# Batch norm coefficients computed inside the stages that use them, and the last layer's row norms and scatters taken by pairs of groups

## The chip, the cores and the metric

The kernel runs on one core of a Trainium2 chip. The core has five engines that are ordered against each other by semaphores alone: TensorE (PE in the profile; its weight loads are PEld), VectorE (DVE), ScalarE (ACT), GpSimd (POOL) and SyncE (SP). 16 DMA engines move data; transfers are issued here by SP (plain ones) and by POOL (indirect ones: a row gather or a row scatter by a column of indices). The metric is the device time of one execution in microseconds.

## The reference, cut to what matters

Four graph layers work on x of 10000 nodes by 512 features with 5000 edges; each is followed by a residual and a row norm. The second and the last layer contain a batch norm, that is a mean and a variance of every feature over all nodes, and these are what the change touches:

```
x = layernorm(x + L0(x))                      # two products, edge sums
# second layer ("sage"):
h = mean_agg @ W_l.T + b_l + x @ W_r.T
h = (h - mean0(h)) * rsqrt(var0(h) + eps) * gamma + beta
x = layernorm(x + relu(h) + x)
x = layernorm(x + L2(x))                      # two attention convolutions
# last layer ("gcn"):
h = segment_sum(norm * (x @ W.T)[row]) + b
h = (h - mean0(h)) * rsqrt(var0(h) + eps) * gamma + beta
x = layernorm(x + gelu(h) + x)
```

## The kernel before

The nodes are padded to 10240 and cut into 20 groups of 512 rows; a group is four subtiles of 128 rows. The program is a list of stages. `Kernel.run` (L303 to L318) writes each stage's part for each engine, and after every stage each engine drains and waits until all five have done so: a barrier. Inside a stage the order on each engine is the order of the code, and the engines wait for each other by semaphores.

A batch norm takes two steps. The product stage (`sage_stage`, `gcn_stage`) leaves h with the features on the partitions and collects `bn_stats`. Then `norm_coefficients_stage` (L2269), a stage of its own, turns them into a scale and a shift per feature: four aggregations on DVE (L2281), an addition and a power of -1/2 on POOL (L2293, L2295), three small operations on DVE (L2284 to L2288). The stage behind it takes `bn_scale` and `bn_shift` as operands of an activation.

For "sage" that is `batch_norm_stage`. SP loads h of the first two groups, POOL gathers the eight subtiles of the nodes' own rows of these groups (`own_rows`, L1885), ACT applies the norm and the relu (L2493), PE turns the result to rows, DVE adds the residual (L2454, which waits for all four own-row subtiles of the group), takes the row statistics and finishes the row norm, and the rows go on through a transposing DMA into PE products with the next layer's weights.

For the last layer it is `output_stage`. h is held in SBUF. For each group ACT applies norm and gelu (L3705, four operations), PE turns it (L3726), DVE adds the residual per subtile (L3694) and takes the row statistics (`moments_of`: `bn_stats` L1847, `settle` L1849, `bn_aggr` L1850) and the negated means (L3699). POOL makes 1/sigma (L1856, L1859) and the shift (L3677) of four columns, one per subtile, ACT applies both (L3716), and POOL scatters the four subtiles to `out` (L3665). The scatters of group g-1 stand behind the arithmetic of group g on POOL:

```
            norm.pool(pool, i, u)
            ...
            nc.gpsimd.tensor_tensor(shift[:, u, :], shift[:, u, :], norm.power[:, u, :], ALU.mult).then_inc(shifted.sem, 1)
            if g:
                store(g - 1)
        store(G - 1)
```

SP loads x of group g+4 when group g has taken its residual. `settle` (L127) is a semaphore increment in an instruction of its own, which carries the wait for the `bn_stats` ahead of it; nobody waits for that semaphore.

Of the kernel before, what the change touches and what calls it, by code (L numbers as in the profile page):

```python
# [13 lines left out]
P = 128  # L14
# [4 lines left out]
S = 4  # L19
# [2248 lines left out]

def norm_coefficients_stage(kn, gamma, beta, scale=1.0):  # L2269

    nc, take = kn.nc, kn.sig.take
    mem = ExitStack()
    mv = kn.buffer(mem, "c_mv", [P, 4, 2], F32)
    rstd = kn.buffer(mem, "c_rstd", [P, 4], F32)
    neg = kn.buffer(mem, "c_neg", [P, 4], F32)
    steps = take("coef_steps", 9)

    def vector(dve):
        v = nc.vector
        for m in range(4):  # L2280
            v.bn_aggr(mv[:, m, :], kn.bn_stats[:, m, :]).then_inc(steps.sem, 1)  # L2281

        dve.wait_ge(steps.sem, steps.at(6))
        v.tensor_tensor(kn.bn_scale[:], rstd[:], kn.vec[:, gamma:gamma + 4], ALU.mult).then_inc(steps.sem, 1)  # L2284
        dve.wait_ge(steps.sem, steps.at(7))
        v.tensor_tensor(neg[:], mv[:, :, 0], kn.bn_scale[:], ALU.mult).then_inc(steps.sem, 1)
        dve.wait_ge(steps.sem, steps.at(8))
        v.tensor_tensor(kn.bn_shift[:], kn.vec[:, beta:beta + 4], neg[:], ALU.subtract).then_inc(steps.sem, 1)  # L2288

    def gpsimd(pool):  # L2290
        g = nc.gpsimd
        pool.wait_ge(steps.sem, steps.at(4))
        g.tensor_scalar(rstd[:], mv[:, :, 1], EPS * scale * scale, None, ALU.add).then_inc(steps.sem, 1)  # L2293
        pool.wait_ge(steps.sem, steps.at(5))
        g.tensor_tensor(rstd[:], rstd[:], kn.minus_half[:, 0:1].broadcast_to([P, 4]), ALU.pow).then_inc(steps.sem, 1)  # L2295

    mem.close()
    return {"vector": vector, "gpsimd": gpsimd}


def batch_norm_stage(kn, layer):
# [17 lines left out]
    if sage:  # L2319
# [91 lines left out]
    def gpsimd(pool):  # L2411
        def bias(i, u):

            pool.wait_ge(lo_done.sem, lo_done.at((i * 2 + u) * S + S))
            nc.gpsimd.tensor_tensor(o[u][:], o[u][:], kn.fc_b[:].unsqueeze(1).broadcast_to([P, S, D]), ALU.add)\
                .then_inc(biased[u].sem, 1)

        def load_own(g):
            i, u = divmod(g, 2)
            pool.wait_ge(y_done[u].sem, y_done[u].at(i * S))  # L2420
            for s in range(S):
                own_rows(kn, pool, x[u][:, s, :], g, s, x_in[u])


        sides = [(kn.src_by, kn.src_at_i), (kn.dst_by, kn.dst_at_i)]
        ends = [(out, at, t) for t in range(d.tiles) for out, at in sides]
        per = -(-len(ends) // G)
        load_own(0)
        load_own(1)
        for g in range(G):  # L2430
            norm.pool(pool, *divmod(g, 2))
            if g + 2 < G:
                load_own(g + 2)
            bias(*divmod(g, 2))
            for out, at, t in ends[g * per:(g + 1) * per]:
                look_up(kn, pool, out, at, t, found)
        pool.wait_ge(found.sem, found.at(16 * 2 * d.tiles))
        nc.gpsimd.tensor_copy(kn.src_i[:], kn.src_by[:, :, 1]).then_inc(negated.sem, 1)
        nc.gpsimd.tensor_scalar(kn.dst_logits_i[:], kn.dst_by[:, :, 1], float(GAT_ROW // LOGITS), None, ALU.mult)\
            .then_inc(negated.sem, 1)  # L2440
        pool.wait_ge(negated.sem, negated.at(2))
        nc.gpsimd.tensor_scalar(kn.src_dinv_neg[:], kn.src_by[:, :, 0], -1.0, None, ALU.mult).then_inc(negated.sem, 1)
        pool.wait_ge(negated.sem, negated.at(3))

    def vector(dve):
# [31 lines left out]
        def group_alone(i, u, last):  # L2477
# [11 lines left out]
    def scalar(act):  # L2489
# [1132 lines left out]
def output_stage(kn, held):  # L3622


    nc, d, dram, take = kn.nc, kn.d, kn.dram, kn.sig.take
    G = d.groups
    B = 4
# [33 lines left out]
    def gpsimd(pool):  # L3661
# [7 lines left out]

        for g in range(G):  # L3670
            i, u = divmod(g, 2)
            if g >= 2:
                pool.wait_ge(rows_out.sem, rows_out.at((g - 1) * S))
            norm.pool(pool, i, u)
            pool.wait_ge(norm.rstd.sem, norm.rstd.at(g * 2 + 2))
            pool.wait_ge(negated.sem, negated.at(g + 1))
            nc.gpsimd.tensor_tensor(shift[:, u, :], shift[:, u, :], norm.power[:, u, :], ALU.mult).then_inc(shifted.sem, 1)  # L3677
            if g:
                store(g - 1)
        store(G - 1)  # L3680
# [3 lines left out]
    def vector(dve):  # L3684
        v = nc.vector
        for g in range(G):
            i, u = divmod(g, 2)
            b = g % B
            dve.wait_ge(x_in[b].sem, x_in[b].at(16 * (g // B + 1)))
            if g >= 2:  # L3690
                dve.wait_ge(rows_out.sem, rows_out.at((g - 1) * S))
            for s in range(S):
# [3 lines left out]
                dve.wait_ge(y_done.sem, y_done.at(g * S + s + 1))  # L3696
                norm.moments_of(dve, x[g][:, s, :], s, i, u)
            dve.wait_ge(norm.seen.sem, norm.seen.at((g + 1) * 2 * S))
            v.tensor_scalar(shift[:, u, :], norm.moments[:, u, :, 0], -1.0, None, ALU.mult).then_inc(negated.sem, 1)  # L3699

    def scalar(act):
        def apply(g):
            for m in range(4):
                own = held.rows[g][m]
                act.activation(own, own, ACT.Gelu, scale=kn.bn_scale[:, m:m + 1],  # L3705
                               bias=kn.bn_shift[:, m:m + 1]).then_inc(f_done.sem, 1)

        apply(0)
        apply(1)
        for g in range(G):  # L3710
            u = g % 2
            if g + 2 < G:
                apply(g + 2)
            act.wait_ge(shifted.sem, shifted.at(g + 1))
            for s in range(S):
                act.activation(x[g][:, s, :], x[g][:, s, :], ACT.Identity, scale=norm.power[:, u, s:s + 1],  # L3716
                               bias=shift[:, u, s:s + 1]).then_inc(rows_out.sem, 1)

# [15 lines left out]
def graph_layers_kernel(nc, nodes, edges, io):  # L3734
# [16 lines left out]
    with ExitStack() as ctx:  # L3751
# [89 lines left out]
```

## Time and profile before

| | us |
|---|---|
| median of 3 runs | 3812.99 (3811.76 to 3815.6) |
| the profiled execution, its own time | 3817.86 |
| its span, from the first to the last instruction | 3816.0 |
| coefficients of "sage", from the first aggregation to the next stage's first load | 1128.23 to 1132.88 |
| coefficients of the last layer, from the first aggregation to the first gelu | 3644.39 to 3648.96 |
| output stage, from its first load to its last scatter issued | 3648.95 to 3806.85 |

Times inside a profile are counted from the start of the span. The profiled execution is 4.87 us longer than the median of the runs, and 1.86 us of its time lie outside its span. In the rows below, a number in brackets is the idle time of the engine just before an instruction, with what ended it; a row with "x4" stands for four equal instructions in sequence, from the first one's start to the last one's end.

### The profile page before, as it was taken

What the parts mean: (1) busy time and instruction counts of PE and PEld (TensorE: products, weight loads), DVE (VectorE), ACT (ScalarE), POOL (GpSimd) and SP (SyncE); (2) the same over time, 40 slices, a digit from 0 to 9 for tenths busy, and PEclk for the clock granted to TensorE, in tenths of its full rate; (3) what the DMA queues carried; (4) which work ended last, traced back from release to release, by engine and by line L of the source; (5) the groups of instructions that cost most, each with busy time, mean ns of one, the idle gap of its engine ahead of it and who ended that gap; (6) DMA issues with size and microseconds to landing.
All of it is one profiled execution on the core that took longest, in us unless ns stands there. A gap on an engine that the chain in (4) does not pass through costs nothing. (4 is left out here: it accounts for less than half of the span.)

```text
span 3816.0 us, 54506 instructions
## 1 busy us (share of the span) xinstructions
PE 3332.8 (87%) x18968; PEld 2029.2 (53%) x18968; DVE 1998.9 (52%) x3718; ACT 1430.8 (37%) x2551; POOL 1638.7 (43%) x1419
## 2 busy tenths in 40 slices
PE   4669998989988999979998899998989599897953
PEld 3224443445645766657775566665655355453543
DVE  7347776754545444244442643402766488433676
ACT  1323332443324444333332333323544244253366
POOL 3347775323547666322111432312544466322346
PEclk7789999989989999989999999998999799998975
DMA  2667774655659989698884989844775577366466
GB/s 82 202 174 197 201 196 122 222 163 182 213 193 252 284 270 274 198 233 224 223 217 139 259 210 207 199 109 157 223 240 183 214 258 259 138 214 172 144 216 225
DMA packets 601425, 771.73 MB, mean 202 GB/s; under 512 B 382934, under 2 KB 383190, under 8 KB 599200
## 3 DMA queue, kind: packets, MB, share of 16 engines
q1 hardware_dynamic: 525344, 535.62, 47.5%
q0 software_dynamic: 75904, 233.90, 21.4%
q8 instruction: 93, 1.52, 0.2%
q14 instruction: 84, 0.69, 0.1%
HBM read 420.55 MB, written 263.75 MB: 179 GB/s over the span
## 5 line engine op out<-in xcount | busy, mean ns | idle before, releaser
L351 PE MATMUL bank<-w_lo,t_r_hi 128*128 128x344 f16 (+1 forms) x2560 | 839.1, 328 | 0.0
L352 PE MATMUL bank<-w_hi,t_r_hi 128*128 128x344 f16 (+1 forms) x2560 | 838.8, 328 | 0.0
L350 PE MATMUL bank<-w_hi,w_lo 128*128 128x344 f16 (+1 forms) x2240 | 717.0, 320 | 47.2 <-DMA w_lo<-g_row_lo 31.3
L351 PE MATMUL bank<-w_lo,w_hi 128*128 128x344 f16 (+1 forms) x1280 | 420.3, 328 | 0.0
L352 PE MATMUL bank<-w_hi 128*128 128x344 f16 (+1 forms) x1280 | 420.0, 328 | 0.0
L350 PE MATMUL bank<-w_hi 128*128 128x344 f16 (+1 forms) x1216 | 396.8, 326 | 22.9 <-DMA w_hi<-t_row_lo 19.4
L352 PEld LDWEIGHTS bank<-w_hi,t_r_hi 128*128 128x128 f16 x2560 | 251.4, 98 | 169.6 <-issue 1.7
L351 PEld LDWEIGHTS bank<-w_lo,t_r_hi 128*128 128x128 f16 x2560 | 251.4, 98 | 160.9 <-issue 1.3
L350 PEld LDWEIGHTS bank<-w_hi,w_lo 128*128 128x128 f16 x2240 | 219.9, 98 | 178.9 <-issue 42.8
L1438 POOL DMA_INDIRECT a_own<-h,edge_tables x80 | 82.2, 1028 | 533.8 <-PE bank L1700 388.0
L350 PE MATMUL bank<-l_z_hi,w_lo 128*128 128x512 f16 x640 | 245.1, 383 | 1.4 <-DVE l_z_lo L3562 1.4
L2875 DVE SCALAR_TENSOR_TENSOR t_z<-w_lo,t_z 128x256 f32<-128x256 f32 x192 | 139.5, 784 | 203.2 <-DMA w_lo<-h 200.7
L351 PE MATMUL bank<-l_z_lo,w_hi 128*128 128x512 f16 x640 | 245.1, 383 | 0.0
L352 PE MATMUL bank<-l_z_hi,w_hi 128*128 128x512 f16 x640 | 244.9, 383 | 0.0
L2849 POOL TENSOR_TENSOR t_row_lo<-t_r,t_row_hi 128x1024 f16<-128x1024 f32 x48 | 105.7, 2203 | 281.9 <-ACT t_row_hi L2896 281.8
L2515 ACT ACTIVATE b_wide<-bank 128x344 f32<-128x344 f32 x240 | 109.0, 456 | 252.6 <-PE bank L352 251.3
L1700 PE MATMUL bank<-a_rows,a_lhs 128*128 128x256 f32 x640 | 158.0, 391 | 23.9 <-DVE a_lhs L1521 23.9
L350 PEld LDWEIGHTS bank<-w_hi 128*128 128x128 f16 x1216 | 119.8, 99 | 96.9 <-issue 21.4
L352 PEld LDWEIGHTS bank<-w_hi 128*128 128x128 f16 x1280 | 125.9, 98 | 85.1 <-issue 0.8
L351 PEld LDWEIGHTS bank<-w_lo,w_hi 128*128 128x128 f16 x1280 | 125.8, 98 | 84.0 <-issue 0.7
L1878 POOL DMA_INDIRECT t_z<-sum_gat,slot_i x96 | 99.9, 1040 | 116.9 <-SPq L317 91.2
L1700 PEld LDWEIGHTS bank<-a_rows,a_lhs 128*128 128x128 f32 x640 | 121.8, 195 | 47.7 <-DVE a_lhs L1521 28.8
(413 smaller groups left out, 6889.3 us busy)
## 6 DMA issues: line engine op xcount, KB each, us to landing
w_lo<-h SPq DMA_DIRECT2D x154, 512.0 KB, 6.3
h<-b_wide SPq DMA_DIRECT2D x80, 516.0 KB, 3.4
h<-w_hi SPq DMA_DIRECT2D x80, 516.0 KB, 2.9
sum_gat<-a_out SPq DMA_DIRECT2D x80, 514.0 KB
sum<-e_out SPq DMA_DIRECT2D x80, 256.0 KB
g_x<-in_x SPq DMA_DIRECT2D x20, 1024.0 KB, 5.4
x<-g_y SPq DMA_DIRECT2D x20, 1024.0 KB, 5.0
h<-l_h SPq DMA_DIRECT2D x20, 1024.0 KB, 6.1
```

Source lines behind the costliest of these rows:

```text
L350: pe.matmul(out, s_lo, m_hi, start=(k == 0), stop=False)
L351: pe.matmul(out, s_hi, m_lo, start=False, stop=False)
L352: mm = pe.matmul(out, s_hi, m_hi, start=False, stop=last)
L1438: pool.indirect_dma_start(self.own[w][:], None, self.logits_dram, bass.IndirectOffsetOnAxis(ap=kn.dst_logits_i[:, t:t + 1], axis=0), bound ...
L1700: ins = pe.matmul(self.total[h // 2][:, (h % 2) * C:(h % 2 + 1) * C], self.lhs[:, h, :], self.rows[w][:, LOGITS + h * C:LOGITS + (h + 1) * ...
L1878: pool.indirect_dma_start(out, None, sums, bass.IndirectOffsetOnAxis(ap=kn.slot_i[:, g * S + s:g * S + s + 1], axis=0), bounds_check=kn.d. ...
L2515: act.activation(wide[s][:, n * THIRD:(n + 1) * THIRD], mm[n], ACT.Copy, scale=UNSCALE)\
L2849: nc.gpsimd.tensor_tensor(row_lo[:, s, :], r_f[s % 2][:], row_hi[:, s, :], ALU.subtract)\
L2875: ins = v.scalar_tensor_tensor(out=z[u][:, s, cols], in0=hrow[:, s, cols], scalar=z[u][:, s, HC + h:HC + h + 1], in1=z[u][:, s, cols], op0 ...
```

## The change

The coefficients are no longer a stage. `norm_coefficients` returns the parts for DVE and POOL and the semaphore that counts its nine steps; the stage that takes the coefficients writes these parts into its own programs. Two barriers, with the drains of all engines, go. ACT waits for the ninth step ahead of its first activation. The small buffers move into a table that is no longer in use (`place_i`). In the batch norm stage POOL issues two of the first group's own-row gathers ahead of its coefficient operations and the rest behind them.

In the output stage the row norms go by pairs of groups: POOL works on eight columns at a time, then scatters the eight subtiles of the pair before; ACT does the eight gelus of the next pair and then the eight row norms of this one; DVE writes the negated means once per pair. `settle` is no longer there.

```
-def norm_coefficients_stage(kn, gamma, beta, scale=1.0):
+def norm_coefficients(kn, gamma, beta, scale=1.0):
-    mem = ExitStack()
-    mv = kn.buffer(mem, "c_mv", [P, 4, 2], F32)
...
+    room = kn.place_i[:, 0:16].bitcast(F32)
...
-    return {"vector": vector, "gpsimd": gpsimd}
+    return steps, vector, gpsimd
 def batch_norm_stage(kn, layer):
...
-        load_own(0)
+        load_own(0, range(0, 2))
+        coef_gpsimd(pool)
+        load_own(0, range(2, S))
         load_own(1)
...
+        coef_vector(dve)
         if sage:
             in_pairs(dve, G, group)
...
+        act.wait_ge(coef.sem, coef.at(9))
         if sage:
             apply(0, 0)
 def output_stage(kn, held):
...
+        coef_gpsimd(pool)
+        for j in range(H):
+            q = j % 2
+            if j >= 2:
+                pool.wait_ge(rows_out.sem, rows_out.at((j - 1) * 2 * S))
+            pool.wait_ge(seen.sem, seen.at((j + 1) * 4 * S))
+            nc.gpsimd.tensor_tensor(power[:, q, :], moments[:, q, :, 1], kn.eps[:, 0:1].broadcast_to([P, 2 * S]), ALU.add)\
...
+            nc.gpsimd.tensor_tensor(power[:, q, :], power[:, q, :], kn.minus_half[:, 0:1].broadcast_to([P, 2 * S]), ALU.pow)\
...
+            nc.gpsimd.tensor_tensor(shift[:, q, :], shift[:, q, :], power[:, q, :], ALU.mult).then_inc(shifted.sem, 1)
+            if j:
+                store(j * 2 - 2)
+                store(j * 2 - 1)
+        store(G - 2)
         store(G - 1)
...
+        coef_vector(dve)
         for g in range(G):
...
-                norm.moments_of(dve, x[g][:, s, :], s, i, u)
...
+                v.bn_stats(stats[:, u, s, :], x[g][:, s, :]).then_inc(seen.sem, 1)
+                dve.wait_ge(seen.sem, seen.at(g * (2 * S) + 2 * s + 1))
+                v.bn_aggr(moments[:, q, u * S + s, :], stats[:, u, s, :]).then_inc(seen.sem, 1)
+            if u == 1:
+                dve.wait_ge(seen.sem, seen.at((g + 1) * 2 * S))
+                v.tensor_scalar(shift[:, q, :], moments[:, q, :, 0], -1.0, None, ALU.mult).then_inc(negated.sem, 1)
...
+        act.wait_ge(coef.sem, coef.at(9))
         apply(0)
         apply(1)
-        for g in range(G):
...
+        for j in range(H):
+            for g in (j * 2 + 2, j * 2 + 3):
+                if g < G:
+                    apply(g)
+            act.wait_ge(shifted.sem, shifted.at(j + 1))
+            for n in range(2 * S):
...
-        kn.add(norm_coefficients_stage(kn, V_SAGE_G, V_SAGE_BETA, 1.0 / UNSCALE))
...
-            kn.add(norm_coefficients_stage(kn, V_GCN_G, V_GCN_BETA))
```

What stands on POOL at the start of the batch norm stage before the change (`c_mv`, `c_rstd`: the coefficients' buffers; `b_x`: own rows; in brackets the semaphores that a row waits for, `meet` being the barrier's):

```order
L2293 TENSOR_SCALAR c_rstd<-c_mv 128x4 [waits negated,coef_steps,meet]
L2295 TENSOR_TENSOR c_rstd<-c_rstd,minus_half 128x4 [waits coef_steps]
L1885 DMA b_x_124<-x,place_at_i 128x512 [waits y_done_0,meet]
L1885 DMA b_x_124<-x,place_at_i 128x512 x3
L1885 DMA b_x_125<-x,place_at_i 128x512 [waits y_done_1]
L1885 DMA b_x_125<-x,place_at_i 128x512 x3
```

And in the changed program, where the coefficients lie in `place_i`:

```order
L1885 DMA b_x_121<-x,place_at_i 128x512 [waits negated,y_done_0,meet]
L1885 DMA b_x_121<-x,place_at_i 128x512
L2295 TENSOR_SCALAR place_i<-place_i 128x4 [waits coef_steps]
L2297 TENSOR_TENSOR place_i<-place_i,minus_half 128x4 [waits coef_steps]
L1885 DMA b_x_121<-x,place_at_i 128x512 [waits y_done_0]
L1885 DMA b_x_121<-x,place_at_i 128x512
L1885 DMA b_x_122<-x,place_at_i 128x512 [waits y_done_1]
L1885 DMA b_x_122<-x,place_at_i 128x512 x3
```

Two gathers moved ahead of the two coefficient operations, and the second barrier's wait is gone.

What stands on ACT at the start of the output stage before (the last activation of `gcn_stage`, the load of the table that holds the gelu, the first gelus):

```order
L3592 ACTIVATE l_x_228<-bank,vec 128x512 [waits mid] x4
L3705 ACT_TABLE_LOAD [waits meet]
L3705 ACTIVATE w_hi<-w_hi,bn_shift,bn_scale 128x512 [waits meet]
L3705 ACTIVATE w_hi<-w_hi,bn_shift,bn_scale 128x512 x11
L3716 ACTIVATE o_x_258<-o_x_258,o_shift,n_power 128x512 [waits shift_done]
```

And in the changed program:

```order
L3598 ACTIVATE l_x_225<-bank,vec 128x512 [waits mid] x4
L3729 ACT_TABLE_LOAD [waits coef_steps]
L3729 ACTIVATE w_hi<-w_hi,bn_shift,bn_scale 128x512 [waits meet]
L3729 ACTIVATE w_hi<-w_hi,bn_shift,bn_scale 128x512 x15
L3742 ACTIVATE o_x_252<-o_x_252,o_shift,o_power 128x512 [waits shift_done]
```

Before, the table load stands ahead of the wait for the barrier that ends the coefficients; now it stands behind the wait for the coefficients' semaphore.

What stands on POOL in the output stage for two successive groups before:

```order
L1856 TENSOR_TENSOR n_power<-n_moments,eps 128x4 [waits n_seen,rows_out0]
L1859 TENSOR_TENSOR n_power<-n_power,minus_half 128x4 [waits n_rstd]
L3677 TENSOR_TENSOR o_shift<-o_shift,n_power 128x4 [waits negated,n_rstd]
L3665 DMA out<-o_x_259,place_at_i 10240x512 [waits rows_out0]
L3665 DMA out<-o_x_259,place_at_i 10240x512 x3
```

And for a pair in the changed program:

```order
L3688 TENSOR_TENSOR o_power<-o_moments,eps 128x8 [waits n_seen]
L3691 TENSOR_TENSOR o_power<-o_power,minus_half 128x8 [waits n_rstd]
L3695 TENSOR_TENSOR o_shift<-o_shift,o_power 128x8 [waits negated,n_rstd]
L3677 DMA out<-o_x_252,place_at_i 10240x512 [waits rows_out0]
L3677 DMA out<-o_x_252,place_at_i 10240x512 x3
L3677 DMA out<-o_x_253,place_at_i 10240x512 [waits rows_out0]
L3677 DMA out<-o_x_253,place_at_i 10240x512 x3
```

Three operations and four scatters per group have become three operations of twice the columns and eight scatters per pair.

## Rows read from the trace of the kernel before

**Rows 1.** The page: busy time of each engine over the span, share, instructions.

```profile
PE 3332.8 (87%) x18968; PEld 2029.2 (53%) x18968; DVE 1998.9 (52%) x3718; ACT 1430.8 (37%) x2551; POOL 1638.7 (43%) x1419
```

**Rows 2.** Windows: stretch, length, busy us of five engines, TensorE clock, DMA share, GB/s.

```profile
1200.00:1300.00 100.00, 100.00 (x704) 69.54 (x702) 48.10 (x95) 44.67 (x88) 66.14 (x53) 1.00 0.93 276
3700.00:3720.00 20.00, 9.92 (x45) 8.82 (x44) 17.86 (x39) 16.14 (x24) 15.44 (x21) 0.50 0.93 302
```

**Rows 3.** Timeline by engine, "sage" coefficients and the batch norm's start: start, us, instruction.

```profile
1128.23 2.36 DVE L2281 BATCH_NORM_AGGREGATE c_mv<-bn_stats 128x2 f32<-128x120 f32 x4 [3.79 <-SPq L317]
...
1143.59 0.69 DVE L2454 SCALAR_TENSOR_TENSOR b_y<-b_x,bank 128x512 f32<-128x512 f32 x1 [10.88 <-DMA b_x<-x,place_at_i]
...
1138.04 2.92 ACT L2493 ACTIVATE b_h<-b_h,bn_shift,bn_scale 128x512 f32<-128x512 f32 x4 [14.80 <-DMA b_h<-h]
...
1133.55 1.16 POOL L1885 DMA_INDIRECT b_x<-x,place_at_i  x1 [1.42 <-DVEq L317]
...
1137.62 1.00 POOL L1885 DMA_INDIRECT b_x<-x,place_at_i  x1 [0.30 <-issue]
...
1132.88 17.66 SPq L2353 DMA_DIRECT2D b_h<-h  x4
```

**Rows 4.** Windows of the same columns, with POOL and DVE work on own rows only.

```profile
1138.00:1142.00 4.00, 0.00 (x0) 3.08 (x4) 0.50 1.04 392
```

**Rows 5.** Timeline by engine, the output stage's start.

```profile
3654.50 0.69 DVE L3694 SCALAR_TENSOR_TENSOR o_x<-o_x,bank 128x512 f32<-128x512 f32 x1 [5.62 <-DMA o_x<-x]
3655.22 0.69 DVE L1847 BATCH_NORM_STATS2 n_stats<-o_x 128x6 f32<-128x512 f32 x1
3656.06 0.18 DVE L1850 BATCH_NORM_AGGREGATE n_moments<-n_stats 128x2 f32<-128x6 f32 x1
3656.16 0.65 DVE L3694 SCALAR_TENSOR_TENSOR o_x<-o_x,bank 128x512 f32<-128x512 f32 x1
...
3661.16 0.17 DVE L3699 TENSOR_SCALAR o_shift<-n_moments 128x4 f32<-128x4 f32 x1
3661.25 0.69 DVE L3694 SCALAR_TENSOR_TENSOR o_x<-o_x,bank 128x512 f32<-128x512 f32 x1
...
3644.41 1.28 ACT L3705 ACT_TABLE_LOAD   x1 [0.65 <-PEq L317]
3648.96 8.57 ACT L3705 ACTIVATE w_hi<-w_hi,bn_shift,bn_scale 128x512 f32<-128x512 f32 x12 [3.27 <-DVEq L317]
...
3651.99 5.12 PE L3726 MATMUL bank<-ident,w_hi 128*128 128x128 f32 x32 [8.95 <-ACT w_hi L3705]
```

**Rows 6.** Timeline of POOL, one group of the output stage.

```profile
3703.24 0.22 POOL L1856 TENSOR_TENSOR n_power<-n_moments,eps 128x4 f32<-128x4 f32 x1
3703.53 1.04 POOL L1859 TENSOR_TENSOR n_power<-n_power,minus_half 128x4 f32<-128x4 f32 x1
...
3705.39 1.04 POOL L3665 DMA_INDIRECT out<-w_hi,place_at_i  x1 [0.54 <-issue]
...
3709.28 0.98 POOL L3665 DMA_INDIRECT out<-w_hi,place_at_i  x1 [0.31 <-issue]
3710.26 0.23 POOL L1856 TENSOR_TENSOR n_power<-n_moments,eps 128x4 f32<-128x4 f32 x1
```

**Rows 7.** Timeline of POOL, the last group's arithmetic and the last scatter.

```profile
3794.70 0.23 POOL L1856 TENSOR_TENSOR n_power<-n_moments,eps 128x4 f32<-128x4 f32 x1
...
3805.88 0.97 POOL L3665 DMA_INDIRECT out<-o_x,place_at_i  x1 [0.30 <-issue]
```

**Rows 8.** Timeline of ACT, the kernel's first table load.

```profile
22.44 1.28 ACT L590 ACT_TABLE_LOAD   x1 [22.44 <-DMA fc_b<-in_fc_b]
23.73 0.21 ACT L590 ACTIVATE vec_scaled<-vec 128x4 f32<-128x4 f32 x1
```

**Rows 9.** Source line L130, `settle`: ns min/median/max, first and last start.

```profile
L130 DVEq EVENT_SEMAPHORE  x320: 21/21/21, 245.0 to 3791.7; - x160
```

**Rows 10.** Source line L2177, POOL's power on 40 columns: ns min/median/max.

```profile
L2177 POOL TENSOR_TENSOR edge_tables<-edge_tables,minus_half x1: 6800/6800/6800, 1099.7 to 1099.7; 128x40 f32<-128x40 f32 x1
```

More of the change, by code:

```diff
@@ L2292, in gpsimd @@
         pool.wait_ge(steps.sem, steps.at(4))
-        g.tensor_scalar(rstd[:], mv[:, :, 1], EPS * scale * scale, None, ALU.add).then_inc(steps.sem, 1)
+        g.tensor_scalar(rstd, mv[:, :, 1], EPS * scale * scale, None, ALU.add).then_inc(steps.sem, 1)
         pool.wait_ge(steps.sem, steps.at(5))
-        g.tensor_tensor(rstd[:], rstd[:], kn.minus_half[:, 0:1].broadcast_to([P, 4]), ALU.pow).then_inc(steps.sem, 1)
-    mem.close()
-    return {"vector": vector, "gpsimd": gpsimd}
+        g.tensor_tensor(rstd, rstd, kn.minus_half[:, 0:1].broadcast_to([P, 4]), ALU.pow).then_inc(steps.sem, 1)
+    return steps, vector, gpsimd
 def batch_norm_stage(kn, layer):
@@ L2416, in bias, with load_own @@
                 .then_inc(biased[u].sem, 1)
-        def load_own(g):
+        def load_own(g, subtiles=range(S)):
             i, u = divmod(g, 2)
             pool.wait_ge(y_done[u].sem, y_done[u].at(i * S))
-            for s in range(S):
+            for s in subtiles:
                 own_rows(kn, pool, x[u][:, s, :], g, s, x_in[u])
@@ L3625, in output_stage @@
     nc, d, dram, take = kn.nc, kn.d, kn.dram, kn.sig.take
-    G = d.groups
+    G, H = d.groups, d.groups // 2
     B = 4
@@ L3631, in output_stage @@
     assert len(x) >= G
-    shift = kn.buffer(mem, "o_shift", [P, 2, S], F32)
-    norm = Norm(kn, mem)
+    stats = kn.buffer(mem, "o_stats", [P, 2, S, 6], F32)
+    moments = kn.buffer(mem, "o_moments", [P, 2, 2 * S, 2], F32)
+    power = kn.buffer(mem, "o_power", [P, 2, 2 * S], F32)
+    shift = kn.buffer(mem, "o_shift", [P, 2, 2 * S], F32)
+    coef, coef_vector, coef_gpsimd = norm_coefficients(kn, V_GCN_G, V_GCN_BETA)
     tp = [kn.bank[0:4], kn.bank[4:8]]
@@ L3639, in output_stage @@
     y_done = take("y_done_0", S * G)
-    negated = take("negated", G)
-    shifted = take("shift_done", G)
+    seen = take("n_seen", 2 * S * G)
+    powered = take("n_rstd", 2 * H)
+    negated = take("negated", H)
+    shifted = take("shift_done", H)
     rows_out = take("rows_out0", S * G)
@@ L3668, in store @@
                     .then_inc((first_stored if g < B else stored).sem, 16)
-        for g in range(G):
[L3671 to L3679, printed above, removed]
+        coef_gpsimd(pool)
[5 more added lines that the diff above has]
+            nc.gpsimd.tensor_tensor(power[:, q, :], moments[:, q, :, 1], kn.eps[:, 0:1].broadcast_to([P, 2 * S]), ALU.add)\
+                .then_inc(powered.sem, 1)
+            pool.wait_ge(powered.sem, powered.at(j * 2 + 1))
+            nc.gpsimd.tensor_tensor(power[:, q, :], power[:, q, :], kn.minus_half[:, 0:1].broadcast_to([P, 2 * S]), ALU.pow)\
+                .then_inc(powered.sem, 1)
+            pool.wait_ge(powered.sem, powered.at(j * 2 + 2))
+            pool.wait_ge(negated.sem, negated.at(j + 1))
+            nc.gpsimd.tensor_tensor(shift[:, q, :], shift[:, q, :], power[:, q, :], ALU.mult).then_inc(shifted.sem, 1)
[3 more added lines that the diff above has]
+        store(G - 2)
         store(G - 1)
@@ L3685, in vector @@
         v = nc.vector
+        coef_vector(dve)
         for g in range(G):
[L3687 to L3688 removed]
+            j, u = divmod(g, 2)
+            b, q = g % B, j % 2
             dve.wait_ge(x_in[b].sem, x_in[b].at(16 * (g // B + 1)))
[L3690 to L3691 removed]
+            if j >= 2:
+                dve.wait_ge(rows_out.sem, rows_out.at((j - 1) * 2 * S))
             for s in range(S):
@@ L3706, in apply @@
                                bias=kn.bn_shift[:, m:m + 1]).then_inc(f_done.sem, 1)
+        act.wait_ge(coef.sem, coef.at(9))
         apply(0)
         apply(1)
[L3710 to L3717, printed above, removed]
+        for j in range(H):
[4 more added lines that the diff above has]
+            for n in range(2 * S):
+                g, s = j * 2 + n // S, n % S
+                act.activation(x[g][:, s, :], x[g][:, s, :], ACT.Identity, scale=power[:, j % 2, n:n + 1],
+                               bias=shift[:, j % 2, n:n + 1]).then_inc(rows_out.sem, 1)
     def tensor(pe):
```

13 lines of the change are left out of this document (6 added, 7 removed).

## The prediction

> **What bounds the kernel now.** I read the page first: PE is busy 87% of the span [rows 1]. But the change touches two short places, so their stages decide, and I read windows and timelines there. In the batch norm stage of "sage" PE is busy without a gap from 1200 us on [rows 2], so that stage lasts as long as its PE work and its start count; anything that brings the first product forward shifts the whole stage. Its start [rows 3]: the aggregations begin at 1128.23, the barrier behind the coefficients opens for SP's first load of h at 1132.88, the load lands at 1138.04 (5.16 us), and DVE begins at 1143.59, after 10.88 us of waiting for own rows gathered by POOL, whose fourth gather was issued at 1137.62. The DMA engines are full meanwhile, 392 GB/s [rows 4].
>
> The output stage is not PE's: in 20 us PE is busy 9.9, DVE 17.9, ACT 16.1 and POOL 15.4 [rows 2], and these numbers don't name the bound, since the scatters' issue gaps count as idle. The timeline does. DVE needs 3661.25 - 3654.50 = 6.75 us per group [rows 5], POOL 3710.26 - 3703.24 = 7.02, with no idle time but "issue" [rows 6]. So POOL paces the stage: the last group's arithmetic starts at 3794.70 and its last scatter at 3805.88 [rows 7].
>
> **The change, part by part.** All times are those of the profiled execution.
>
> "Sage" start. Without the second barrier SP issues at 1128.23 what it issued at 1132.88: 4.65 us earlier, landing near 1133.4. POOL starts its first gather 0.67 after SP, as before (1133.55 against 1132.88), so at 1128.9; the next follows at 1130.4 (the later ones are 1.30 apart) and ends at 1131.4. The aggregations end at 1130.59, so the coefficients on POOL are held 0.6 to 0.8 us by the two gathers. From the aggregations' end to SP's load were 2.29 us, barrier included; the coefficients are then ready near 1133.4, level with h. That addition is hidden by the load; without that cover it would cost the 0.8. Gathers three and four follow the power (which ends near 1132.8) by 0.54, the gap that stands ahead of the first DMA behind arithmetic [rows 6]: 1133.35 and 1134.65, against 1137.62 for the fourth, 2.97 earlier. The second group's gathers, queued behind them, also come 2.97 earlier and are wanted only after DVE's first group. DVE waits for all four. If the fourth takes the same 5.97 us to DVE's start, the gain is 2.97; if the bytes decide, as the full DMA engines [rows 4] say, all traffic begins 4.65 earlier and the gain is 4.65. I take 4.2, nearer to the bytes.
>
> Start of the output stage. The coefficients begin as before, and SP's loads of x come 4.6 us earlier, which takes away DVE's 5.62 us wait [rows 5]. It does not bring DVE forward by as much, because something else is late next: the table load. It took 1.28 us at 3644.41, under the coefficients; the order shows it now behind the wait for them. The coefficients are ready at 3648.96 as before, so the first gelu moves from 3648.96 to 3650.25, PE from 3651.99 to 3653.3, and the first subtile needs four transposes: 0.64 us at 5.12/32 each, up to 0.9. DVE begins at about 3654.2 instead of 3654.50: 0.3 us of gain. The kernel's first table load is followed by its activation 0.01 us after its end [rows 8], so 1.29 is the price. The Trainium skill's "ScalarE: Activation LUTs" (What ACT_TABLE_LOAD costs) counts 1.28 us for the load and 1.38 for a drain, 2.66 per switch; by that the sum would come out 1.4 us later, and the trace does not agree.
>
> DVE's pace. Between `bn_stats` and `bn_aggr` stand 0.15 us (3655.22 + 0.69 to 3656.06) where `settle` sits; behind the residual, with the wait on the instruction itself, 0.03 [rows 5]. `settle` itself takes 0.021 [rows 9]. So a subtile gets shorter by 0.02 to 0.12; I take 0.12, since the two gaps stand in the same loop. Its parts are 0.72, 0.84 and 0.10 from start to start, 1.66 for a group's first subtile, whose residual takes 0.69, and 1.62 for the others (0.65): 6.52 in all, and 0.23 of the group's 6.75 go around L3699, which now comes once per pair. A pair: 8 x 1.50 + 0.08 + 0.23 = 12.3, taken as 12.35 (13.15 with 0.02).
>
> POOL's pace. In a group [rows 6] the first scatter starts 2.15 us after the addition, the fourth 3.89 later, the next addition 0.98 after that. The power on 4 columns takes 1.04, on 40 columns 6.80 [rows 10], so 0.16 per column and 1.68 on 8. Bounds: 1.04, if small ones cost the same, and 2.08, if it doubles. The two other operations take 0.2; twice that is their upper bound, and I add nothing. Scatters are 1.28 apart (the last eight, of two groups, too: they run from 2.15 after 3794.70 to 3805.88 [rows 7]). A pair: 2.15 + 0.64 + 7 x 1.28 + 0.98 = 12.75, with a little for waits 12.8 (12.1 to 13.2), against 2 x 7.02 = 14.04.
>
> ACT has 16 activations of 0.71 (8.57/12 [rows 5]) per pair, 11.4 us, and gives no bound. But it now does eight row norms before it returns to gelus: from POOL's start of a pair 2.3 to the shift, 5.7 of row norms, 2.9 of gelus, 0.9 of transposes, 11.8 in all, and then DVE's 12.35: 24.2 from one pair to the next but one, where POOL needs 25.6. That leaves over 1 us of cover; a POOL pair under 12.1 would lay it bare.
>
> What pairs cost. POOL can scatter only when the second pair's statistics are done: 3654.2 + 2 x 12.35 + 0.2 = 3679.1. Eight more periods give 3679.1 + 8 x 12.8 = 3781.5 for the last pair's arithmetic, and behind it still stand 16 scatters, where before eight stood: 2.15 + 0.64 + 15 x 1.28 = 22.0. The last scatter starts at 3803.5 instead of 3805.88, 2.4 us earlier. So of 9 x 1.24 us saved on POOL most goes into the longer filling and emptying.
>
> **Sum.** 4.2 + 2.4 = 6.6 us. The profiled execution (3817.86) would come to 3811.3; it is 4.87 above the median of the runs, and the median, 3812.99, to 3806.4, which is 0.17% faster. About 0.2%, 7.6 us, is what a measurement of this kernel can tell from no change, so the likeliest verdict is no difference that can be told, with the sign of a gain.
>
> **The rivals.**
>
> (a) The gap at `settle` does not go. Then DVE needs 8 x 1.62 + 0.31 = 13.3 per pair and becomes the bound: its tenth pair ends at 3654.2 + 133 + 0.2 = 3787.4, the last scatter starts at 3809.4, 3.5 later than before, and 4.2 - 3.5 leaves 3812.3. Against it stand the two gaps [rows 5]; for it, that the instruction itself has only 0.021 us [rows 9]. The Trainium skill's "VectorE: DVE Perf Modes" (Rules for kernel authors) says of chained DVE operations to minimise their count and not the semaphores, which would make this the outcome.
>
> (b) The power on 8 columns costs what 4 cost. POOL's pair is then 12.1, DVE's 12.35 the bound: the last arithmetic at 3777.9, the last scatter at 3799.3, 6.6 earlier; the median at 3802.2. For it speaks only that small operations have a fixed part; the slope to 40 columns speaks against.
>
> (c) On the other side: the DMA engines, not POOL, pace the mixed stream. A pair moves two loads of 1 MB and as much in scatters, 4.19 MB; in 12.8 us that is 328 GB/s, where the stage now runs 302 with the engines 93% busy [rows 2]. If bursts of eight scatters beside the loads leave it at 298, a pair keeps 14.06, the last scatter comes at 3679.1 + 8 x 14.06 + 22.0 = 3813.6, and the median goes to 3816.5. It decides from 13.6 us per pair (slower at all) and 14.6 (by 0.2%, 287 GB/s). Against it: 392 GB/s were moved with loads and gathers mixed [rows 4], and POOL's rows show no wait on a DMA.
>
> (d) The removed barrier at "sage" does nothing for the first product, because something behind DVE's start sets it: 2.4 alone remain, 3810.6. Against: the 10.88 us wait stands at the head of the chain.
>
> **How the numbers follow.** The main case gets 0.62, (a) 0.11, (b) 0.15, (c) 0.07, (d) 0.05. The main case's own range, from the bounds 2.97 to 4.65 and 12.6 to 13.0 per pair, is 3804 to 3810. Of it I give 0.4 to below 3805.4, the line of 0.2%, since both terms are sums of small rows and a run's median moves by 1 to 2 us. Faster: 0.62 x 0.4 + 0.15 = 0.40; slower, half of (c) and a little: 0.05; the same 0.55. The range takes in (b) and (a) and leaves out (c): 3801 to 3812.5.
>
> **What would show it.** Right: DVE's first residual in "sage" about 11 us after the aggregations begin (15.4 now); the table load behind DVE's coefficients and the first gelu near 6 us after the aggregations begin; 0.03 between `bn_stats` and `bn_aggr`; POOL without idle time from the second pair on, 12.8 per pair, a power of 1.7. Wrong: DVE without gaps and POOL waiting for it (a), POOL's power at 1.0 (b), scatters further apart than 1.28 or DVE waiting for x (c).

## The result, and the profile after

The changed kernel takes 3805.99 us (median of 22 runs, 3800.92 to 3810.37) against 3812.95 us for the kernel before (22 runs, 3806.51 to 3818.51): a ratio of 0.9983 with a 95% interval of 0.9977 to 0.9989, 6.96 us less. Forecast were 3806.4 and 6.6 us. The gain is real, since the interval excludes 1, and its middle is just under the 0.2% that the prediction named as the line.

The profiled execution has a span of 3799.6 us, 16.4 less than before. That is more than the runs show, so I didn't explain it as a whole: between any two profiled executions, stages that no edit touches differ by several microseconds. The two changed stages are read instead, each from the start of its aggregations, and those readings repeat well: in seven kernels with the same "sage" code the stage is 491.9 to 492.2 us long from barrier to barrier, and in the three with the same output stage 168.74 to 168.79.

**The whole and one window.** The page's line of engines, and the window that [rows 2] has for the kernel before (length, busy us of PE, PEld, DVE, ACT, POOL, then PE's clock, DMA share, GB/s):

```profile
PE 3318.9 (87%) x18968; PEld 2021.2 (53%) x18968; DVE 2008.9 (53%) x3708; ACT 1429.7 (38%) x2551; POOL 1629.7 (43%) x1389
```

```profile
3700.00:3720.00 20.00, 11.15 (x60) 10.92 (x61) 18.47 (x40) 17.19 (x25) 15.73 (x18) 0.68 0.97 335
```

POOL has 30 operations fewer (ten groups of three) and DVE ten fewer, and nothing in the page tells more than that. The window shows the DMA engines at 335 GB/s where they were at 302 (over 60 us, 326 against 301): in the steady part a pair's bytes now go in 12.80 us instead of two groups' 14.04. Over the whole stage the gain is smaller, as filling and emptying have grown.

**"Sage".** Timelines by engine of the changed kernel (start, us, engine, line, operation, in brackets the idle time ahead and what ended it):

```profile
1124.02 2.36 DVE L2283 BATCH_NORM_AGGREGATE place_i<-bn_stats 128x2 f32<-128x120 f32 x4 [3.78 <-SPq L317]
...
1134.64 0.69 DVE L2458 SCALAR_TENSOR_TENSOR b_y<-b_x,bank 128x512 f32<-128x512 f32 x1 [5.41 <-DMA b_x<-x,place_at_i]
...
1127.59 1.05 POOL L2297 TENSOR_TENSOR place_i<-place_i,minus_half 128x4 f32<-128x4 f32 x1
1128.84 1.15 POOL L1885 DMA_INDIRECT b_x<-x,place_at_i  x1 [0.19 <-issue]
1130.29 1.00 POOL L1885 DMA_INDIRECT b_x<-x,place_at_i  x1 [0.30 <-issue]
...
1129.32 2.92 ACT L2498 ACTIVATE b_h<-b_h,bn_shift,bn_scale 128x512 f32<-128x512 f32 x4 [10.29 <-DVE bn_shift L2290]
...
1164.84 0.47 PE L350 MATMUL bank<-w_hi,w_lo 128*128 128x344 f16 x1 [6.63 <-ACT b_wide L2520]
...
1616.01 1.75 SPq L2623 DMA_DIRECT2D w_lo<-h  x4
```

The same two last places in the kernel before:

```profile
1173.77 0.47 PE L350 MATMUL bank<-w_hi,w_lo 128*128 128x344 f16 x1 [5.62 <-ACT b_wide L2515]
...
1624.91 1.74 SPq L2617 DMA_DIRECT2D w_lo<-h  x4
```

DVE's first residual stands 10.62 us behind the aggregations, where it stood 15.36 behind them [rows 3]: 4.74 less. The products of the first group, which wait for a DMA, gain a little more (+25.42 instead of +30.62). The products of the second group, which wait for ACT, start at +40.82 instead of +45.54, 4.72 less, and the next stage's first load is issued at +491.99 instead of +496.68, 4.69 less. So what the first residual gains is still there at the stage's end, as PE's full windows [rows 2] led one to expect.

**Output stage.** Its start and POOL's pairs:

```profile
3630.38 2.36 DVE L2283 BATCH_NORM_AGGREGATE place_i<-bn_stats 128x2 f32<-128x120 f32 x4
...
3634.95 1.28 ACT L3729 ACT_TABLE_LOAD   x1 [5.20 <-DVE bn_shift L2290]
3636.24 11.39 ACT L3729 ACTIVATE w_hi<-w_hi,bn_shift,bn_scale 128x512 f32<-128x512 f32 x16
...
3640.46 0.69 DVE L3715 SCALAR_TENSOR_TENSOR o_x<-o_x,bank 128x512 f32<-128x512 f32 x1 [5.59 <-PE bank L3752]
3641.19 0.70 DVE L3718 BATCH_NORM_STATS2 o_stats<-o_x 128x6 f32<-128x512 f32 x1
3641.92 0.18 DVE L3720 BATCH_NORM_AGGREGATE o_moments<-o_stats 128x2 f32<-128x6 f32 x1
...
3652.85 0.69 DVE L3715 SCALAR_TENSOR_TENSOR o_x<-o_x,bank 128x512 f32<-128x512 f32 x1
...
3665.19 0.20 POOL L3688 TENSOR_TENSOR o_power<-o_moments,eps 128x8 f32<-128x8 f32 x1 [10.18 <-DVE o_moments L3720]
...
3690.86 0.22 POOL L3688 TENSOR_TENSOR o_power<-o_moments,eps 128x8 f32<-128x8 f32 x1
3691.16 1.67 POOL L3691 TENSOR_TENSOR o_power<-o_power,minus_half 128x8 f32<-128x8 f32 x1
...
3703.66 0.22 POOL L3688 TENSOR_TENSOR o_power<-o_moments,eps 128x8 f32<-128x8 f32 x1
...
3767.65 0.22 POOL L3688 TENSOR_TENSOR o_power<-o_moments,eps 128x8 f32<-128x8 f32 x1
...
3789.66 0.97 POOL L3677 DMA_INDIRECT out<-o_x,place_at_i  x1 [0.30 <-issue]
```

The table load now stands behind DVE's `bn_shift`, and the first gelu follows it 0.01 us after its end. `bn_stats` ends at 3641.89 and `bn_aggr` starts at 3641.92: 0.03 us where 0.15 stood [rows 5]. A pair takes DVE 3652.85 - 3640.46 = 12.39 us and POOL 3703.66 - 3690.86 = 12.80; after 3665.19 POOL waits for DVE no more. The last scatter is issued 159.28 us after the aggregations begin, 2.21 less than before (3805.88 - 3644.39 = 161.49 [rows 5, 7]; the aggregations are the "coefficients of the last layer" of the table above).

4.7 and 2.2 make 6.9, beside the 6.96 of the medians. The interval of the ratio runs from 4.2 to 8.8 us, so that the two agree so closely is chance.

### The profile page after: what moved, and what is told of

It is laid out like the page before. It is cut to its first block, busy times and chain, and to the rows that moved or that the text cites. A ratio compares the mean times of both kernels' runs of the same rounds, so it can differ in the third digit from the quotient of the medians.

```text
span 3799.6 us, 54355 instructions
## 1 busy us (share of the span) xinstructions
PE 3318.9 (87%) x18968; PEld 2021.2 (53%) x18968; DVE 2008.9 (53%) x3708; ACT 1429.7 (38%) x2551; POOL 1629.7 (43%) x1389
## 4 chain that ended last, share of the span: by engine, by line
PE 75%; DVE 9%; DMA 6%; issue 3%; ACT 2%; POOL 2%; SPq 1%; POOLq 0%; DVEq 0%; ACTq 0%; PEldq 0%
PE bank L350 21%; PE bank L352 21%; PE bank L351 21%; PE bank L1700 3%; DVE o_stats L3718 1%; DMA w_hi<-x_biased 1%; PE bank L3339 1%; DMA e_last<-e_out 1%; PE bank L1313 1%; PE bank L2238 1%; PE bank L1827 1%; PE bank L1679 1%; PE bank L2544 1%; DVE t_z L2881 1%; DMA w_lo<-t_row_lo 1%
## 5 line engine op out<-in xcount | busy, mean ns | idle before, releaser
L2881 DVE SCALAR_TENSOR_TENSOR t_z<-w_lo,t_z 128x256 f32<-128x256 f32 x192 | 147.6, 827 | 195.1 <-DMA w_lo<-h 192.0
```

What stands on the lines that cost most here:

```text
L2881: ins = v.scalar_tensor_tensor(out=z[u][:, s, cols], in0=hrow[:, s, cols], scalar=z[u][:, s, HC + h:HC + h + 1], in1=z[u][:, s, cols], op0 ...
```

## The experiments

The theory is that of the prediction: "sage" gains because what its first residual waits for is issued earlier; the output stage is POOL's, so the pairs win a little, the removed `settle` is needed to keep DVE from becoming the bound, and the table load eats what the missing barrier would give. Six kernels test these steps one at a time, and three more try for a faster version. Each time is compared with the kernel before, timed beside it; the changed kernel's own ratio is 0.9983.

**The table load under cover.** The changed kernel with one activation ahead of ACT's wait for the coefficients:

```
+        spare = kn.place_i[:, 16:17].bitcast(F32)
+        act.activation(spare, spare, ACT.Gelu)
         act.wait_ge(coef.sem, coef.at(9))
         apply(0)
```

> One Gelu on a spare 128x1 tile stands ahead of the output stage's wait for its coefficients, so that the load of the Gelu table falls under the coefficients again. Mine: the load took 1.28 us alone on ACT's path in the changed kernel (aggregations at 3630.38, load at 3634.95, first gelu at 3636.24), so the first gelu comes at +4.6 after the aggregations (from +5.86), DVE's first work at +8.8 (from +10.08), the last scatter at +158.0 (from +159.28): the stage 1.3 us shorter. By the Trainium skill's figure of a drain behind a table load ("ScalarE: Activation LUTs", What ACT_TABLE_LOAD costs) it would be an estimated 2.7 us. Rival: the product or a load of rows is what DVE waits for, and the stage keeps its length (+159.3).

```profile
3631.97 1.28 ACT L3733 ACT_TABLE_LOAD   x1
...
3637.03 8.56 ACT L3729 ACTIVATE w_hi<-w_hi,bn_shift,bn_scale 128x512 f32<-128x512 f32 x12 [3.56 <-DVE bn_shift L2290]
...
3632.50 2.36 DVE L2283 BATCH_NORM_AGGREGATE place_i<-bn_stats 128x2 f32<-128x120 f32 x4
...
3641.24 0.69 DVE L3715 SCALAR_TENSOR_TENSOR o_x<-o_x,bank 128x512 f32<-128x512 f32 x1 [4.25 <-PE bank L3754]
...
3790.44 0.97 POOL L3677 DMA_INDIRECT out<-o_x,place_at_i  x1 [0.30 <-issue]
```

The load begins 0.53 us ahead of the aggregations and ends under them. The first gelu comes at +4.53, DVE's first work at +8.74, the last scatter at +157.94: 1.34 us earlier than in the changed kernel, from an edit of two lines. The ratio is 0.9982 (0.9972 to 0.9991); a time of the whole kernel can't show so little, the stage can. The Trainium skill's "ScalarE: Activation LUTs" (What ACT_TABLE_LOAD costs) counts a drain of 1.38 us on top of the 1.28; here 1.34 come back in all, and the trace has no room for the drain.

**`settle` put back.** The changed kernel, and between the two statistics:

```
                 dve.wait_ge(seen.sem, seen.at(g * (2 * S) + 2 * s + 1))
+                settle(dve, kn)
                 v.bn_aggr(moments[:, q, u * S + s, :], stats[:, u, s, :]).then_inc(seen.sem, 1)
```

> The changed kernel with the separate semaphore instruction between bn_stats and bn_aggr put back, 80 times in the output stage. Mine: the gap between the two goes from 0.03 us to 0.15 us, a pair of groups on DVE from 12.39 us to 13.3 to 13.4 us; that is over POOL's 12.80 us a pair, so DVE becomes the bound: POOL waits for DVE at every pair, and the last scatter comes at about +165 us after the aggregations (from +159.3), 5 to 6 us longer than the changed kernel and 3 to 4 us longer than before's +161.5. Rival: the semaphore instructions cost nothing, as the Trainium skill has it ("VectorE: DVE Perf Modes", Rules for kernel authors), and the last scatter stays at +159.3.

```profile
3633.39 2.36 DVE L2283 BATCH_NORM_AGGREGATE place_i<-bn_stats 128x2 f32<-128x120 f32 x4 [0.15 <-DVEq L317]
...
3647.45 0.69 DVE L3718 BATCH_NORM_STATS2 o_stats<-o_x 128x6 f32<-128x512 f32 x1
3648.29 0.18 DVE L3721 BATCH_NORM_AGGREGATE o_moments<-o_stats 128x2 f32<-128x6 f32 x1 [0.15 <-DVE o_stats L3718]
...
3670.36 0.20 POOL L3688 TENSOR_TENSOR o_power<-o_moments,eps 128x8 f32<-128x8 f32 x1 [11.43 <-DVE o_moments L3721]
...
3697.18 0.19 POOL L3688 TENSOR_TENSOR o_power<-o_moments,eps 128x8 f32<-128x8 f32 x1 [0.59 <-DVE o_moments L3721]
...
3710.54 0.20 POOL L3688 TENSOR_TENSOR o_power<-o_moments,eps 128x8 f32<-128x8 f32 x1 [0.59 <-DVE o_moments L3721]
...
3799.74 0.97 POOL L3677 DMA_INDIRECT out<-o_x,place_at_i  x1 [0.30 <-issue]
```

The gap is back at 0.15, POOL's period is DVE's, 3710.54 - 3697.18 = 13.36, and each pair on POOL begins with a wait for DVE. The last scatter is issued at +166.35, 7.07 later than in the changed kernel and 4.9 later than before. That is more than the 5 to 6 expected, though the pace came as forecast: the second pair's arithmetic starts at +36.97 instead of +34.81, so 2.16 of the 7.07 lie in the filling, and 4.91 in the eight periods behind it. The time agrees: 3812.0 us, ratio 0.9996 (0.9986 to 1.0006). With the pairs, and with `settle` left in, no gain of the change could be told. The Trainium skill's "VectorE: DVE Perf Modes" (Rules for kernel authors) says to minimise the number of chained operations and not the semaphores; taken to mean that `settle` costs nothing, it does not hold here, where 80 semaphore instructions of their own cost 7 us.

**Groups instead of pairs, and `settle` alone.** First the changed kernel with units of one group (the size of a unit is now a list; the loops go over its entries):

```
+    sizes = [1] * G
+    H = len(sizes)
+    starts = [sum(sizes[:k]) for k in range(H + 1)]
...
-            pool.wait_ge(seen.sem, seen.at((j + 1) * 4 * S))
+            pool.wait_ge(seen.sem, seen.at(starts[j + 1] * 2 * S))
```

> The changed kernel with the last layer's norms and scatters by one group at a time; no separate semaphore instructions, and the two coefficients made inside the stages, stay as in the changed kernel. Mine: POOL takes 7.0 us for a group (before's period) against 6.4 us a group in pairs, but starts 6.2 us earlier, since the first group's moments are ready when half a pair's are; 20 groups at 7.0 us and the scatters of one group behind them put the last scatter at about +160.3 us (from +159.28): the pairs are worth about 1 us in all. Rival: a pair saves POOL 1.24 us and the saving adds up over nine pairs with nothing paid for it: last scatter at about +170 us.

And the kernel before without `settle` in its output stage, all else as it was:

```
-                norm.moments_of(dve, x[g][:, s, :], s, i, u)
+                v.bn_stats(norm.stats[:, u, s, :], x[g][:, s, :]).then_inc(norm.seen.sem, 1)
+                dve.wait_ge(norm.seen.sem, norm.seen.at(g * (2 * S) + 2 * s + 1))
+                v.bn_aggr(norm.moments[:, u, s, :], norm.stats[:, u, s, :]).then_inc(norm.seen.sem, 1)
```

> The kernel before with the separate semaphore instructions between bn_stats and bn_aggr left out in the output stage alone; norms and scatters by one group, barriers and coefficient stages as before. Mine: POOL at 7.0 us a group sets the end there, so a faster DVE only brings the first group's moments forward: last scatter at about +160.6 us after the aggregations against +161.49, under 1 us. Rival: DVE was the bound or near it and 80 gaps of 0.12 us come off the stage: last scatter at about +152 us.

Aggregations and last scatter, of the groups and then of the kernel before without `settle`:

```profile
3632.52 2.36 DVE L2283 BATCH_NORM_AGGREGATE place_i<-bn_stats 128x2 f32<-128x120 f32 x4
...
3793.13 0.97 POOL L3682 DMA_INDIRECT out<-o_x,place_at_i  x1 [0.30 <-issue]
```

```profile
3638.80 2.36 DVE L2281 BATCH_NORM_AGGREGATE c_mv<-bn_stats 128x2 f32<-128x120 f32 x4
...
3799.23 0.97 POOL L3665 DMA_INDIRECT out<-o_x,place_at_i  x1 [0.31 <-issue]
```

+160.61 and +160.43, within about 0.3 us of what was expected, and both rivals miss by 8 us and more. So the 2.21 us of the output stage come apart: `settle` out, 161.49 to 160.43, 1.06 less; no barrier and no stage of its own, 160.43 to 160.61, nothing (what it could give goes to the uncovered table load, which the first experiment puts at 1.3 us); pairs, 160.61 to 159.28, 1.33 less. The ratios of the whole kernels are 0.9985 (0.9975 to 0.9995) and 1.0001 (0.9991 to 1.0010).

**The place of the coefficients among the gathers.** At "sage" POOL has two gathers, the coefficients, two gathers. Two kernels move the coefficients ahead of all four, or behind them:

```
-        load_own(0, range(0, 2))
         coef_gpsimd(pool)
-        load_own(0, range(2, S))
+        load_own(0)
```

> The changed kernel with POOL's two coefficient steps of the first product's stage ahead of all four gathers of its first own rows, where two gathers stood ahead of them. Mine: what the stage's start waits for is the later of the coefficients' chain and the rows' gathers; the coefficients come no earlier than the aggregations allow (POOL's add at about +3.2 after they begin), so the gathers start behind them and the fourth is issued at about +8.2 instead of +6; DVE's first residual at +12.3 to +13.5 (from +10.62), the stage 1.7 to 2.9 us longer than the changed kernel's 491.94 us. Rival: the load of h, or the clock of the first products, sets the start, and the stage keeps its length.

```
-        load_own(0, range(0, 2))
+        load_own(0)
         coef_gpsimd(pool)
-        load_own(0, range(2, S))
```

> The changed kernel with all four gathers ahead of POOL's two coefficient steps. Mine: the gathers come no earlier than POOL can issue them one behind the other, and the coefficients now stand behind four of them: POOL's last coefficient step ends at about +6, DVE's bn_shift and with it ACT's first apply at about +7.9 (from +5.30), DVE's first residual at about +11.9 (from +10.62): the stage about 1.2 us longer. Rival: the rows are all that DVE waits for, they land earlier with nothing between the gathers, and the stage is 1 to 2 us shorter than the changed kernel's 491.94 us.

Coefficients first (POOL's fourth gather; DVE; then four us of the whole core in the columns of [rows 2]), then gathers first (POOL's fourth gather; ACT; DVE):

```profile
1129.07 2.36 DVE L2283 BATCH_NORM_AGGREGATE place_i<-bn_stats 128x2 f32<-128x120 f32 x4 [3.79 <-SPq L317]
...
1137.21 0.99 POOL L1885 DMA_INDIRECT b_x<-x,place_at_i  x1 [0.30 <-issue]
...
1141.07 0.69 DVE L2457 SCALAR_TENSOR_TENSOR b_y<-b_x,bank 128x512 f32<-128x512 f32 x1 [7.51 <-PE bank L2543]
...
1137.00:1141.00 4.00, 3.64 (x16) 3.27 (x16) 0.00 (x0) 2.97 (x5) 2.99 (x3) 0.50 0.72 214
```

```profile
1127.96 2.36 DVE L2283 BATCH_NORM_AGGREGATE place_i<-bn_stats 128x2 f32<-128x120 f32 x4 [3.79 <-SPq L317]
...
1132.74 1.00 POOL L1885 DMA_INDIRECT b_x<-x,place_at_i  x1 [0.30 <-issue]
...
1135.87 5.75 ACT L2497 ACTIVATE b_h<-b_h,bn_shift,bn_scale 128x512 f32<-128x512 f32 x8 [12.89 <-DVE bn_shift L2290]
...
1140.01 0.69 DVE L2457 SCALAR_TENSOR_TENSOR b_y<-b_x,bank 128x512 f32<-128x512 f32 x1 [4.23 <-PE bank L2543]
```

The first residual comes at +12.00 and +12.05 instead of +10.62, and the stage is 1.36 and 1.43 us longer than in the changed kernel (493.30 and 493.37 us): each delay of the first residual is a delay of the stage.

The coefficients-first kernel came out a little cheaper than the 1.7 to 2.9 expected. Its fourth gather is 1.87 later than in the changed kernel (+8.14 against +6.27), and DVE starts 1.38 later: 3.86 us behind the gather, not 4.35 as there or 5.97 as before [rows 3]. (The profile names the bank as releaser in that row. ACT began at +5.15 there, earlier than in the changed kernel, so the bank had been ready and the gathered rows are meant.) So the rows don't land a fixed time after their issue, but the issue does count here: this gather landed after 3.6 us, at a time when the DMA engines were no longer full, at 214 GB/s against 397 in the four us before.

In the gathers-first kernel the issue does not count. The fourth gather is issued 1.49 us earlier than in the changed kernel (+4.78), with the engines full (400 GB/s from 1131 to 1135), and takes 5.9 us to land, at about +10.7, no earlier than DVE starts on these rows in the changed kernel. That fits rows that land when the bytes asked for ahead of them have passed, for an issue up to +6.27; at +8.14 it is too late for that.

In the gathers-first kernel DVE waits for the coefficients' chain, 4.14 us from ACT's start to DVE's. By that the changed kernel's chain would have been ready at +5.30 + 4.14 = +9.44, 1.2 before its rows: so the 0.7 us by which its coefficients are held should cost nothing. Both ratios, 0.9981 (0.9972 to 0.9991 and 0.9971 to 0.9990), can't tell these kernels from the changed one.

**Towards a faster version.** The experiments suggest single groups first, so that POOL has work early, and pairs later, where they save arithmetic:

```
+    sizes = [1] * 8 + [2] * (G // 2 - 4)
```

> A version meant to beat both: the changed kernel with the Gelu table loaded ahead of the wait for the coefficients, and the last layer's units made of one group for the first eight groups and of two groups for the other twelve. Mine: in pairs POOL starts late (its first arithmetic waits for 8 rows on DVE, and it has no scatters to issue until the second pair's moments are there, at +34.8), in single groups it starts at +16.3 and +22.5 but pays 1.9 us of arithmetic for each group where a pair pays 2.6 for two. With eight single groups first POOL has work from +22.5 on and never waits for DVE after that: 22.5 + 7 x 1.91 + 6 x 2.56 + 80 x 1.28 = 153.7, less the 1.3 us of the table, so a last scatter at +151 to +153 (changed kernel +159.28), the output stage 6 to 8 us shorter than 168.76 us and the kernel at about 3798.5 us. Rival: the DMA queues set the pace of scatters and loads, which the earlier start only makes denser: last scatter at +157 or later.

```profile
3638.05 2.36 DVE L2283 BATCH_NORM_AGGREGATE place_i<-bn_stats 128x2 f32<-128x120 f32 x4 [0.15 <-DVEq L317]
...
3692.28 0.69 DVE L3720 SCALAR_TENSOR_TENSOR w_hi<-w_hi,bank 128x512 f32<-128x512 f32 x1 [0.65 <-ACT w_hi L3750]
...
3711.77 0.20 POOL L3693 TENSOR_TENSOR o_power<-o_moments,eps 128x8 f32<-128x8 f32 x1 [3.06 <-DVE o_moments L3725]
...
3724.20 0.20 POOL L3693 TENSOR_TENSOR o_power<-o_moments,eps 128x8 f32<-128x8 f32 x1 [4.80 <-DVE o_moments L3725]
...
3797.37 0.97 POOL L3682 DMA_INDIRECT out<-o_x,place_at_i  x1 [0.30 <-issue]
```

A miss, and not by the rival's way: +159.32, no better than the changed kernel and 1.4 worse than the early table alone; the whole kernel takes 3803.9 us where I had expected 3798.5, a ratio of 0.9980 (0.9971 to 0.9989). I had let POOL never wait. But where a pair follows single groups, POOL has one group's scatters to issue (5.1 us) while DVE needs 12.4 for the pair: POOL waits 3.06 and 4.80 us. And DVE had no lead to spend, as it stood 0.65 us at a group for the two-deep buffers of moments. The second try gives it one, with moments, power and shift four units deep, gelus four groups ahead and fourteen single groups; a control has the depth with pairs only:

```
-            while applied < min(G, starts[j + 1] + 2):
+            while applied < min(G, starts[j + 1] + 4):
...
-            if j >= 2:
-                dve.wait_ge(rows_out.sem, rows_out.at(starts[j - 1] * S))
+            if j >= 4:
+                dve.wait_ge(rows_out.sem, rows_out.at(starts[j - 3] * S))
```

> A second try at a version that beats both, after the mixed units gave nothing: there DVE waited for ACT's rows at every other single group (0.65 us each, units two deep), so it had no lead when the pairs began, and POOL waited 3.06 and 4.80 us for the first two pairs. Here moments, power and shift are four units deep, ACT makes its Gelu groups four ahead instead of two, and fourteen single groups stand ahead of three pairs. Mine: DVE keeps 6.2 us a group, POOL 7.04 us, so that POOL falls 0.83 us further behind in each and after fourteen has 11.7 us in hand, about what the change to pairs takes; no wait for DVE from the second unit on. POOL's second arithmetic at +21.3, then 13 x 1.91 + 3 x 2.56 + 80 x 1.28: last scatter issued at about +155.3, 4 us ahead of the changed kernel's +159.28; the stage about 165 us (168.76; with the table early alone 167.42). Rival: something else than the two-deep units holds DVE to POOL's pace (the rows' loads, the banks), and the stage stays at 167 us or more.

> The control for it: the same four-deep buffers, Gelu groups four ahead and the table early, with units of two groups throughout as in the changed kernel. Mine: POOL's 12.8 us a pair sets the end whether or not DVE may run ahead, so the stage is that of the table early alone, 167.4 us. Rival: the depth itself brings the gain, and it comes to 165 us too.

Single groups and pairs, then pairs only (aggregations, the one late wait, last scatter):

```profile
3635.32 2.36 DVE L2283 BATCH_NORM_AGGREGATE place_i<-bn_stats 128x2 f32<-128x120 f32 x4 [0.15 <-DVEq L317]
...
3757.42 0.20 POOL L3693 TENSOR_TENSOR o_power<-o_moments,eps 128x8 f32<-128x8 f32 x1 [1.48 <-DVE o_moments L3725]
...
3792.21 0.97 POOL L3682 DMA_INDIRECT out<-o_x,place_at_i  x1 [0.30 <-issue]
```

```profile
3632.04 2.36 DVE L2283 BATCH_NORM_AGGREGATE place_i<-bn_stats 128x2 f32<-128x120 f32 x4 [0.15 <-DVEq L317]
...
3789.99 0.97 POOL L3682 DMA_INDIRECT out<-o_x,place_at_i  x1 [0.31 <-issue]
```

+156.89 and +157.95. The control is the early table alone to 0.01 us, so depth brings nothing by itself. The mixed version is 2.39 us ahead of the changed kernel in the stage, 1.06 of it from the mixing, where I had expected 4 in all: DVE has 6.30 to 6.33 us a group in single groups (it does its negation once a group), not 6.2, so one wait of 1.48 is left. Its ratio to the kernel before is 0.9975 (0.9966 to 0.9984), the control's 0.9974 (0.9962 to 0.9986): both beat the kernel before, and no measured time tells either from the changed kernel's 0.9983.

## Why the prediction was right, and where it was off, point by point

- **"Sage", 4.2 us forecast, 4.7 measured.** The mechanism held. The size is off by half a microsecond and lies just above the upper bound of 4.65, where the bytes alone decide. I weighed a fixed time from the fourth gather to DVE against the bytes and went nearly all the way to the bytes; in the gathers-first kernel an earlier issue brings nothing, which speaks for the bytes alone, and in the coefficients-first kernel a later one does count. Bytes alone give 4.5, as SP's first load came at +0.13, 4.52 earlier than before; no run shows where the other 0.2 come from. The gathers were also a little earlier than I said, 0.19 us behind the power where I took 0.54: the gap of another place [rows 6] did not carry over.
- **The coefficients held by two gathers cost nothing**: worked out from the gathers-first kernel's chain, with 1.2 us of cover; no run takes the hold away alone.
- **Start of the output stage.** The first gelu at +5.86 is what the sum gave; DVE's start at +10.08, where 3654.2 meant +9.8. The 0.3 us of gain didn't come (+10.11 before): from PE's first transpose to DVE went 1.19 us, where I took 0.9. That the table load is what is late next is shown by moving it.
- **DVE's pace, 12.35 forecast, 12.39 measured**, with 0.03 between the statistics. Rival (a) fell; what it would have been is the kernel with `settle` back, at 13.36 a pair where it said 13.3.
- **POOL's pace, 12.8 forecast, 12.80 measured**, the power 1.67 where the slope gave 1.68. Rival (b) fell.
- **Rival (c)**: scatters stay 1.28 apart, 335 GB/s were moved, DVE doesn't wait for x. It fell.
- **Rival (d)** fell at "sage". In the output stage, where I hadn't put it, the missing barrier does bring nothing.
- **The filling and emptying of the pairs.** Second pair at +34.8 (forecast +34.7), last arithmetic at +137.27 (+137.1), last scatter at +159.28 (+159.1). -2.4 forecast, -2.2 measured: 0.1 of the difference is there at the second pair, behind DVE's later start, the rest in eight periods of 12.81.
- **The sum.** 6.6 forecast, 6.96 measured: the two terms miss by 0.5 and 0.2 in opposite directions, so the sum looks better than they do. The premise that about 0.2% is what a measurement can tell was too coarse: with 22 runs of each kernel the interval, 0.9977 to 0.9989, tells 0.17% from no change.
- What the prediction did not take apart is where the 2.4 us come from: it set them against POOL's pace alone. By the runs the pairs give 1.3 and `settle` 1.1, with the barrier at nothing; and `settle` is worth 1.1 with groups but 7 with pairs.

## What to carry to other kernels

Read a pipelined stage as a filling, a pace and an emptying, and work all three out: larger units saved POOL 1.24 us at each step and 1.3 in the whole stage. Where two engines' paces are close (12.39 and 12.80 here), an edit on the one that isn't the bound is what lets the other's edit pay. When a barrier goes, ask what it covered, and issue that (here a table load, with one activation on a spare tile) ahead of the first wait.

## What the runs showed of the hardware that I had not expected

A semaphore instruction with a row of 0.021 us [rows 9] costs 0.12 us between two dependent operations on DVE, the difference of the gaps 0.15 and 0.03, and 7.07 us in 80 places where DVE bounds the stage. From the issue of the fourth gather to DVE's start on its rows went 5.97, 4.35 and 3.86 us in three orders of the same transfers, the last with the engines down to 214 GB/s. POOL's power took 1.04 us on 4 columns, 1.67 on 8 and 6.80 on 40 [rows 6, 10]: 0.16 us a column on top of about 0.4 each time, by these three. So of the 1.24 us that a pair saves on POOL, 2 x 1.04 - 1.67 = 0.41 are the power's, and the rest lies in the other operations and the gaps.
